# A ring of gathered corners that holds two taps in place of three

## The edit

The ring in use holds 2 taps (8 slots) in place of 3 (12 slots), and the slots and the landing semaphores are counted over the image's 72 taps, as 9 isn't a multiple of 2. GpSimd's wait before a tap is thus for the mix two taps back (`DEEP`) in place of three. The allocation of the ring grows to 16 slots, of which the clearing of the second table uses 8 in place of 4, and the output stage puts its two `z` buffers into it. The tile `tT` for prepared corner rows is single in place of double; ScalarE waits for the store of the tile before it. The zero strip becomes one column that is broadcast, and the index copies for the next chunk come one tap sooner.

```diff
@@ -1037,15 +1037,15 @@
     E = W + 1
     NT = CH // P
     NG = TAPS * NT
-    DEEP = 3
+    DEEP = 2
     BEHIND = 2
     RING, ring = DEEP * NT, G.ring
-    assert RING == G.RING
+    assert RING <= G.RING and TAPS * NCH % DEEP == 0
     GN = 11
     NM = 13
     NO = 3 * TAPS
     QUAD, QUADS = 32, P // 32
-    NCLEAR = -(-E * 2 * P // ((RING - HW // (4 * P)) * 4 * P))
+    NCLEAR = -(-E * 2 * P // ((G.RING - HW // (4 * P)) * 4 * P))
     SPAN = 2 * P
     ROUNDS = E * E // SPAN + 1
     TILES = 4
@@ -1105,7 +1105,7 @@
                 return ctx2.enter_context(nc.psum_tensor(name, shape, F32))
             xn2 = sb2("l2_xn", [P, 2, ROWS + 2 * PADH, WP])
             gate = sb2("l2_gate", [P, CH])
-            zero = sb2("d_zero", [P, PADH * WP])
+            zero = sb2("d_zero", [P, 1])
             st3 = sb2("d_stats", [P, NCH * 6])
             mv3 = sb2("d_mv", [P, 2])
             mom, gm = sb2("d_moments", [P, 2]), sb2("d_group_moments", [P, 2])
@@ -1114,7 +1114,7 @@
             x1 = gate
             xn = sb2("d_xn", [P, 2, (ROWS + 3) * E + 2])
             om_s = sb2("d_om", [P, CH])
-            tT = sb2("d_tT", [P, 2, 4 * P])
+            tT = sb2("d_tT", [P, 4 * P])
             mask = sb2("d_mask", [P, NG])
             V, F, T1 = (sb2(f"d_{n}", [P, 2, NG]) for n in ("V", "F", "T1"))
             I = sb2("d_I", [P, 2, NG], mybir.dt.int32)
@@ -1160,9 +1160,9 @@
 
             def table_tile(s, m):
 
-                if s.sampling or m % TILES < 2:
-                    return tT[:, m % 2, :]
-                return samp[:, m % 2, :]
+                if s.sampling or m % TILES == 0:
+                    return tT[:]
+                return samp[:, m % TILES - 1, :]
 
             def table_bank(s, m):
 
@@ -1279,9 +1279,9 @@
                                 apart(pool, s_passed)
                                 for m in range(NT * k, NT * k + NT):
                                     pool.indirect_dma_start(
-                                        out=ring[:, m % RING, :], out_offset=None, in_=flat,
+                                        out=ring[:, (NG * c + m) % RING, :], out_offset=None, in_=flat,
                                         in_offset=bass.IndirectOffsetOnAxis(ap=idx_now[:, c % 2, m:m + 1], axis=0),
-                                    ).then_inc(s_land[k % DEEP], 16)
+                                    ).then_inc(s_land[(TAPS * c + k) % DEEP], 16)
                     passes(pool, image)
 
                 @block.scalar
@@ -1293,7 +1293,7 @@
                         top, bottom = c == 0, c == NCH - 1
                         for r, k in ((0, above if top else 0), (above + ROWS, below if bottom else 0)):
                             if k:
-                                act.activation(dst[:, r:r + k, :], zero[:, 0:k * dst.shape[2]].rearrange("p (h w) -> p h w", h=k),
+                                act.activation(dst[:, r:r + k, :], zero[:, 0:1].unsqueeze(2).to_broadcast([P, k, dst.shape[2]]),
                                                ACT.Copy)
                         lo = above if top else 0
                         n = above + ROWS + below - lo - (below if bottom else 0)
@@ -1320,11 +1320,11 @@
                             act.wait_ge(s_wnow, gG + 1)
                             if c == 0:
                                 act.wait_ge(s_x3, 16 * s.p + 16)
-                        act.wait_ge(s_land[k % DEEP], 16 * NT * (TAPS // DEEP) * gG + 16 * NT * (k // DEEP + 1))
+                        act.wait_ge(s_land[(TAPS * c + k) % DEEP], 16 * NT * (ALL // DEEP) * s.p + 16 * NT * ((TAPS * c + k) // DEEP + 1))
                         after(act, s_turn, TAPS * gG + k, 3)
                         for t in range(NT):
                             m = NT * k + t
-                            r0 = act.activation(R[:, k % 3, t, :], ring[:, m % RING, 0:P], ACT.Copy,
+                            r0 = act.activation(R[:, k % 3, t, :], ring[:, (NG * c + m) % RING, 0:P], ACT.Copy,
                                                 scale=w_now[:, c % 2, 4 * m:4 * m + 1])
                         r0.then_inc(s_r0, 1)
                         if k >= BEHIND:
@@ -1370,7 +1370,7 @@
                         if s.preparing and n in T_TILE:
                             q, m = s.q, T_TILE[n]
                             after(act, s_tabT, ROUNDS * q + m)
-                            before = m - (2 if s.sampling else TILES)
+                            before = m - (1 if s.sampling else TILES)
                             if before >= 0:
                                 act.wait_ge(s_tab[before % TILES], 16 * IMAGE_STORES[before % TILES] * q + 16 * (before // TILES + 1))
                             act.activation(table_tile(s, m), table_bank(s, m)[:].rearrange("p t c -> p (t c)"), ACT.Copy).then_inc(s_tT, 1)
@@ -1652,7 +1652,7 @@
                                     dve.wait_ge(s_acc, first + 2 * (corner - 2) + t // 2 + 1)
                                 mixed = dve.scalar_tensor_tensor(
                                     R[:, k % 3, t, :] if corner == 3 else acc[:, t, :],
-                                    ring[:, m % RING, corner * P:(corner + 1) * P],
+                                    ring[:, (NG * c + m) % RING, corner * P:(corner + 1) * P],
                                     w_now[:, c % 2, 4 * m + corner:4 * m + corner + 1],
                                     R[:, k % 3, t, :] if corner == 1 else acc[:, t, :],
                                     ALU.mult, ALU.add)
@@ -1661,7 +1661,7 @@
                         mixed.then_inc(s_mix, 1)
                         if k == BEHIND + 2 and not (s.first and c == 0):
                             statistics(gG - 1)
-                        if k == 5 and (s.preparing or c + 1 < NCH):
+                        if k == 4 and (s.preparing or c + 1 < NCH):
                             next_chunk(*((s.p, c + 1) if c + 1 < NCH else (s.q, 0)))
 
                     def prepare(s, n):
@@ -1707,7 +1707,7 @@
         std = sb("b_std", [P, 1])
         scale, shift = sb("b_scale", [P, 1]), sb("b_shift", [P, 1])
         x3 = sb("b_x3", [P, 4, HB])
-        z = sb("b_z", [P, 2, HB])
+        z = ring[:, 0:2 * HB // (4 * P), :].rearrange("p (a r) e -> p a (r e)", a=2)
         s_step, s_std, s_z, s_y = (sem(n) for n in ("b_step", "b_std_done", "b_z", "b_y"))
         s_x3 = [sem(f"b_x3_landed{i}") for i in range(4)]
         s_sum, s_stored = sem("b_sum"), sem("b_stored")
@@ -1786,7 +1786,7 @@
         G.shift = sb("shift", [P, B])
         G.gn_sems = [ctx.enter_context(nc.semaphore(n)) for n in ("gn_step", "gn_group_moments", "gn_std")]
         G.gn_done = 0
-        G.KEEP, G.NI, G.RING = 2, 4, 12
+        G.KEEP, G.NI, G.RING = 2, 4, 16
         G.x_landed = [ctx.enter_context(nc.semaphore(f"x_landed{b}")) for b in range(B)]
         for n, stage in (("L0", lambda: layer0(nc, G, d["x"], x1, c_rows)), ("L1", lambda: layer1(nc, G, ctx, x1)),
                          ("L2", lambda: layers2_and_3(nc, G, x1, x3, out))):
```

## What the kernel has to compute

```python
# layer 3, cut; x is (8, 128, 64, 64), KK = 9 taps
om = conv(x, offset_w) + offset_b            # 27 channels
py = dy + base_y; px = dx + base_x           # per tap and position
y0, x0 = floor(py), floor(px); wy1, wx1 = py - y0, px - x0
def corner(yi, xi, wgt):
    valid = (yi >= 0) & (yi < H) & (xi >= 0) & (xi < W)
    g = x[:, clip(yi) * W + clip(xi)]
    return g * (wgt * valid)
samp = corner(y0, x0, (1-wy1)*(1-wx1)) + corner(y0, x0+1, (1-wy1)*wx1) \
     + corner(y0+1, x0, wy1*(1-wx1)) + corner(y0+1, x0+1, wy1*wx1)
samp = samp * sigmoid(m)
out = einsum('bckhw,ock->bohw', samp, dcn_w) + dcn_b
# then batch norm over all images, leaky relu, and the residual sum
```

## Where the time went without the edit

| | |
|---|---|
| time before, median of 3 runs | 6879.97 us (6875.59 to 6888.7) |
| time of the profiled execution | 6882.66 us |
| its span in the profile | 6880.4 us |
| VectorE / TensorE busy over the span | 80% / 81% |
| GpSimd / ScalarE busy over the span | 60% / 50% |
| GpSimd gathers | 2304, 2209.6 us busy, 959 ns mean |
| ScalarE copies of corner 0 | 2304, 736.0 us busy, 1319.9 us idle before them |
| VectorE mixes, three groups | 662.7, 647.5 and 642.9 us busy |

### Profiler output for the unedited kernel

The page is one execution under the profiler, slowest core; times in us unless marked ns, Lnnn a source line. Parts: engine busy times, 40 slices in busy tenths (PEclk is TensorE's granted clock), DMA queues, the critical chain, the costliest instruction groups (busy, mean ns, idle before and its releaser), DMA issues. The chain is left out here.

```text
span 6880.4 us, 89071 instructions
## 1 busy us (share of the span) xinstructions
PE 5589.3 (81%) x21147; PEld 3200.3 (47%) x21147; DVE 5485.4 (80%) x12779; ACT 3430.7 (50%) x7221; POOL 4107.3 (60%) x3871
## 2 busy tenths in 40 slices
PE   4999999999998999999998767667676767676552
PEld 2444444444446888888885333333333333333221
DVE  6999999999996777787885677777778787877667
ACT  4888888888876541111111444444444444444333
POOL 4998999999993000010000577777777777777773
PEclk9999999999999999999999988888797979897665
DMA  5445444444443000000000677777777777777777
GB/s 191 171 181 179 173 166 175 166 171 170 169 171 129 3 4 0 0 25 0 0 0 17 184 242 220 238 220 231 228 226 231 222 240 211 246 211 238 214 209 285
DMA packets 306395, 1093.56 MB, mean 159 GB/s; under 512 B 56560, under 2 KB 58639, under 8 KB 264604
## 3 DMA queue, kind: packets, MB, share of 16 engines
q0 software_dynamic: 187440, 625.23, 30.1%
q1 hardware_dynamic: 118516, 464.08, 18.7%
HBM read 997.72 MB, written 91.37 MB: 158 GB/s over the span
## 5 line engine op out<-in xcount | busy, mean ns | idle before, releaser
L1281 POOL DMA_INDIRECT d_ring<-corner_table,d_idx_now x2304 | 2209.6, 959 | 874.0 <-issue 791.2
L1327 ACT ACTIVATE d_mix<-d_ring,d_w_now 128x128 f32<-128x128 f32 x2304 | 736.0, 390 | 1319.9 <-DMA d_ring<-corner_table,d_idx_now 1247.2
L979 POOL TENSOR_TENSOR X<-X 128x512 f32<-128x512 f32 x1024 | 1288.2, 1274 | 169.0 <-DVE X L1017 152.5
L1481 PE MATMUL d_ps_s<-small,d_mix 128*128 128x128 f32 x2304 | 458.6, 333 | 971.0 <-DVE d_mix L1653 965.3
L1017 DVE TENSOR_TENSOR_SCAN X<-X,m_pB 128x512 f32<-128x512 f32 x896 | 1135.9, 1273 | 0.0
L1653 DVE SCALAR_TENSOR_TENSOR d_acc<-d_ring,d_w_now,d_mix 128x128 f32<-128x128 f32 x2304 | 662.7, 356 | 581.4 <-ACT d_mix L1327 561.4
L873 PE MATMUL m_pY<-X,small 128*128 128x512 f32 x2048 | 1040.3, 605 | 90.1 <-POOL X L979 89.9
L277 PE MATMUL prop_ps<-prop_parts,prop_w_hi 128*128 128x480 f32 (+4 forms) x4536 | 1097.1, 386 | 4.6 <-DVE prop_parts L286 4.6
L1481 PEld LDWEIGHTS d_ps_s<-small,d_mix 128*128 128x128 f32 x2304 | 299.3, 166 | 1507.1 <-DVE d_mix L1653 869.9
L277 PEld LDWEIGHTS prop_ps<-prop_parts,prop_w_hi 128*128 128x128 f32 x4536 | 814.4, 188 | 132.8 <-DVE prop_parts L286 5.4
L1411 PE MATMUL d_ps_out<-d_samp,d_dcn_w 128*128 128x512 f32 x1152 | 788.4, 775 | 0.0
(11 more groups left out here) (231 smaller groups left out, 8108.6 us busy)
## 6 DMA issues: line engine op xcount, KB each, us to landing
X<-c_scratch SPq DMA_DIRECT2D x256, 1024.0 KB, 4.8
d_ring<-corner_table,d_idx_now POOLq DMA_INDIRECT x2304
corner_table<-d_tT SPq DMA_DIRECT2D x120, 256.0 KB, 3.8
X<-in_x SPq DMA_DIRECT2D x8, 2048.0 KB, 15.2
m_res<-in_x SPq DMA_DIRECT2D x64, 256.0 KB, 4.5
x_scratch<-m_res SPq DMA_DIRECT2D x64, 256.0 KB, 2.1
x_scratch<-X SPq DMA_DIRECT2D x8, 2048.0 KB, 8.6
b_x<-x_scratch POOLq DMA_DIRECT2D x16, 1024.0 KB, 11.7
```

The costliest lines, as they stand in the source:

```text
L979: pool.tensor_tensor(hc[:, n % NHC, :], h[:, n, :], Cb[:, n, :], ALU.mult).then_inc(s.HC, 1)
L1281: pool.indirect_dma_start(out=ring[:, m % RING, :], out_offset=None, in_=flat, in_offset=bass.IndirectOffsetOnAxis(ap=idx_now[:, c % 2, m: ...
L1327: r0 = act.activation(R[:, k % 3, t, :], ring[:, m % RING, 0:P], ACT.Copy, scale=w_now[:, c % 2, 4 * m:4 * m + 1])
L1481: turned = pe.transpose(ps_s[k % 3][:, t, :], R[:, k % 3, t, :], G.ident)
```

## Timing with the edit

Change in run time: +14.3%.

The changed kernel takes 7862.09 us (median of 8 runs, 7846.86 to 7867.57) against 6879.18 us before (8 runs beside it): a ratio of 1.1425, with a 95% interval of 1.1413 to 1.1438. It is 983 us slower. The profiled execution took 7872.77 us; its span in the profile is 7870.8 us.

A forecast was written before the change was run, and what follows sets the result against it. GpSimd's gather issue, 5.12 us a tap, was taken as the bound before, the two-tap loop, 6.65 us, after: 880 us more, less some 60 us for sooner landings, plus about 30 us for small delays, gave 7730 us, range 7580 to 7900.

The forecast's parts named there:

- GpSimd may run only two taps ahead of the mixing: Sampling stage: gathers wait for the mix two taps back, 6.65 us a tap instead of 5.12, adding 880 us.
- this loop of about 13.3 us: Ring, first gather to GpSimd's restart after the mix: fits three taps of 5.12 us (15.4 us), not two (10.2 us).
- The rest of the change: Single tile, zero strip, larger table clear and output buffer in the ring: off the path or without effect, no size given.
- the gathers should land a little sooner once fewer are in flight: Gather landings in the sampling stage: 0.1 us a tap sooner, some 60 us less in all.
- The release gap: From the mix's end to GpSimd's next gather after a real wait: 0.81 us, read from one place in the trace.
- The 30 us allowed for small delays: Sampling stage: small delays that the third tap absorbed now count in full, adding about 30 us.
- The strongest way to the other side: Ring: landings of about 1 us, not 4.17, bring the loop under 10.2 us, leaving 6880 us; within 0.2% had chance 0.02.

## Afterwards

### Why the prediction was right, and by how much its terms were off

It forecast 7730 us with a range of 7580 to 7900 us, and 7862 us were measured: the direction, the mechanism and the range held; the point was 132 us too low.

- **Main cause: GpSimd may run only two taps ahead of the mixing.** The forecast said that a tap's gathers would have to wait for the mix two taps back, and that this loop of about 13.3 us doesn't fit in two taps of 5.12 us. That held. In the trace after, the loop takes 12.61 us and GpSimd resumes 1.06 us after the slots are free; half of that, 6.835 us, is the time of a tap, against 5.115 us before, and 1.72 us times 575 steps is 989 us. GpSimd's idle time before gathers rose from 874 to 1867 us. With the ring put back to three taps and all the rest of the change kept, the kernel took 6885.75 us, the time of the kernel before (6883.73 us beside it).
- **The rest of the change is free.** The forecast put the single tile for prepared rows, the zero strip, the larger clearing of the table and the buffers in the ring off the path. The same run with three taps shows it: 1.0001 of the time before, with an interval of 0.9991 to 1.0011. With two taps too the single tile has room: in the trace after it is refilled 12.4 us after the last refill at the soonest, and its store has landed after 5.9 us at the latest.
- **The step that failed: "the gathers should land a little sooner once fewer are in flight", 60 us off the sum.** They didn't. From the start of a tap's last gather to the copy it took 4.06 us on average before and 4.07 us after (medians 3.79 and 3.76 us), although the stage moved its data at 168 GB/s in place of 225 GB/s. The Trainium skill, in "DMA: Bandwidth & Descriptors", section "Anatomy of one DMA — SWDGE (gpsimd) path", gives such a DMA a fixed part of about 2 us, mostly the receipt of its last bytes, and a part by size; by its fit a gather of 256 KB would take 2.6 us, an estimate. The trace after agrees with that size: the median is 3.6 us from the start of GpSimd's instruction to the landing, and 2.65 us without the 0.95 us of the instruction itself. How the time splits into receipt and movement no run here shows.
- **The release gap was mis-sized.** It was read from one row, 0.81 us. That is the floor: 381 of 574 taps of the trace after have 0.81 to 0.85 us. In the other 193 it is longer, 1.55 us on average, in 144 of them with GpSimd still busy with the gathers of the tap between, or done with them for less than 0.5 us, when the slots came free. The mean is 1.06 us, and the 0.25 us more, halved and times 576, are 72 us.
- **The loop was sampled a little short.** Two taps, of 12.43 and 12.67 us (the second is 12.68 us by its rows), stood for a mean of 12.61 us, whose slow taps reach 16.7 us. The forecast's rounded sum of 13.3 us against the measured 13.67 us makes 107 us with the gap's 72 us in it. The 30 us allowed for small delays were meant for this and were too few. These 107 us and the 60 us of the landing, less the 30 us, are 137 us, the 132 us of the miss within 5 us.
- **The strongest way to the other side** was that landings shrink to about 1 us with a shorter queue. They didn't: the shortest landing of a gather in the trace after is 3.0 us from its issue, the median 3.6 us.

With two taps VectorE's mixing lies inside the loop. With a third of the mixes left out the two-tap kernel took 7574.34 us, 288 us less; the same cut with three taps brought 16 us. With four taps in the ring the kernel took 6854.21 us: the three-tap ring had hidden the loop up to the last 30 us. TensorE's granted clock in the stage fell from 0.82 to 0.74 of full speed on average, between its two levels of 1.2 and 2.4 GHz, while TensorE's busy share fell from 67% to 55%. That is no part of the loss as far as the trace shows: its transposes begin when the mix has already freed the slots, and ScalarE's copies waited for them 4 times, 15.2 us in all.

### What to carry to other kernels

A ring of D buffers whose producer needs T for one and whose loop from the first fill to the release takes L (with the time until the producer restarts) runs at the larger of T and L / D; here T = 5.05 us and L = 13.7 us, so two buffers give 6.8 us, and three are enough with only 30 us to be had from a fourth. (Those 30 us are there because L is a mean: the longest loop before was 17.8 us, more than three taps of 5.05 us.) Before a buffer is taken away, add up that loop in the trace over many taps, not one, with landing, copying, mixing and restart in it: engines that look far from busy (here ScalarE with 33% of the stage and VectorE with 57%) still count in it in full. And a deeper ring or a faster consumer is worth little once L / D lies below T (here 32 us and 16 us).

### What the runs showed of the hardware beyond what was expected

The landing of a gather didn't change with how full the queue is, within this stage. From the start of a tap's last gather to the copy there are 3.76 us by the median with two taps in the ring, and 3.74 us with the ring alone back to three. The view of the gathers' own line gives for the kernel after, from the start of the instruction to the landing:

```profile
DMA to landing us min/median/max: 3.0/3.6/5.5
```

The view of the tile d_ring reads otherwise for the ring of three taps:

```profile
DMA to landing us min/median/max: 6.2/17.9/23.5
```

That isn't the time of a gather. For a ring of three or four taps the profile has no landing for any of the 2304 gathers (with two taps it has one for half of them), and the figure is of the six other transfers on that tile: five stores that clear the table, which land after 6.2 to 22.1 us, and one load of 23.5 us. Ask for the landing by the line of the transfer, and where there is none, take the start of the consumer.

The windows view gives for the sampling stage, before and then after, the busy time of each engine, the granted clock, the DMA engines' busy share and GB/s:

```profile
3834.70:6788.60 2953.90, 1979.97 (x6582) 937.07 (x6582) 2255.16 (x8260) 1323.64 (x3396) 2209.61 (x2304) 0.82 0.74 225
```

```profile
3837.50:7780.30 3942.80, 2158.64 (x6582) 1017.28 (x6582) 2245.55 (x8260) 1317.77 (x3396) 2205.72 (x2304) 0.74 0.56 168
```

The DMA engines were busy 74% of the stage and are now at 56%, with the same mean landing. And GpSimd, once it has really waited for the mix, starts its next gather 0.81 us after the mix has ended, where back to back only 0.30 us lie between two gathers; with a ring that is too short this restart is paid once in every loop. What those 0.81 us consist of wasn't tried.
